# Second layer of a fused transformer: plain cross-attention and mixture routing in one block instead of two

## What was changed

The two blocks become one, `attend_and_route`, written out turn by turn (13 turns on TensorE) instead of by loops. Within a turn the engines serve different tile pairs: the attention of pairs n, n - 1 and n - 2, and the second normalisation, the transposes and the router's product of pairs that have left the attention. The attention's first normalisation moves from VectorE to ScalarE. The mask product is made in the first turn alone, with the mask loaded in the layer before. The two tiles of a pair share one maximum, one reciprocal and one set of waits; adding epsilon moves from VectorE to GpSimd as a second small operation before the power. Five gate products stand in turns 6, 8, 9, 10 and 12, two more ahead of the sums, nine behind; they use five banks instead of three, with the same widths and count. ScalarE's Silu for them still follows the routing's exponent. The experts' weights get a wait of their own in the experts' block.

```diff
-                l1_xattn(e, moe, x2, raw)
-                l1_ffn(e, moe, ffn, raw)
+                l1_layer(e, moe, ffn, x2, raw)
...
+                sp.dma_start(e.cs[:, 0, 0:CTX], d["causal"]).then_inc(e.loaded, 16)
+                e.loads += 16
...
+class PlainAttention:
...
+    def scores(self, pe, n):
+        e, s, both = self.e, self.e.s, BATCH * CTX
+        pe.wait_ge(s.hT_ready.sem, s.hT_ready.at(n))
+        pe.wait_ge(s.probs_ready.sem, s.probs_ready.at(n - 1))
+        if n == 0:
+            pe.wait_ge(s.mask_ready.sem, s.mask_ready.at(0))
+            for b in range(BATCH):
+                own = slice(b * both + b * CTX, b * both + (b + 1) * CTX)
+                pe.matmul(e.ps[self.SCORES][:, own], e.ident_bf[:], self.mask[:], start=b == 0, stop=False, skip_group_check=True)
+        for b in range(BATCH):
+            for ch in range(DCH):
+                mm = pe.matmul(e.ps[self.SCORES][:, b * both:(b + 1) * both], self.cT[:, n + b * TILES, ch, :], flat(e.ctxT[:, ch, :, :]),
+                               start=(n > 0 and (b, ch) == (0, 0)), stop=ch == DCH - 1, skip_group_check=True)
+        mm.then_inc(s.scores_psum.sem, 1)
...
+    def normal(self, act_, n):
+        e, s = self.e, self.e.s
+        act_.wait_ge(s.bias_ready.sem, s.bias_ready.at(0))
+        for b in range(BATCH):
+            t = n + b * TILES
+            c = e.nc.scalar.activation(self.c_all[:, t, :], e.x[:, t, :], ACT.Identity, scale=e.rstd[:, t:t + 1], bias=self.less_mean[:, t:t + 1])
+        c.then_inc(s.norm_ready.sem, 1)
...
+    def exp(self, act_, n):
+        e, s = self.e, self.e.s
+        act_.wait_ge(s.max_ready.sem, s.max_ready.at(n))
+        act_.wait_ge(s.mix_psum.sem, s.mix_psum.at(n - 2))
+        act_.wait_ge(s.ln_var.sem, s.ln_var.at(n - 2))
+        for b in range(BATCH):
+            at = b * (BATCH + 1) * CTX
+            ex = e.nc.scalar.activation(self.a[:, n % 2, b, :], e.ps[self.SCORES][:, at:at + CTX], ACT.Exp, bias=self.nmax[:, n % 2, b:b + 1],
+                                        accum_out=self.den[:, n % 2, b:b + 1])
+        ex.then_inc(s.probs_ready.sem, 1)
...
+    def maxima(self, v, n):
+        e, s = self.e, self.e.s
+        v.wait_ge(s.scores_psum.sem, s.scores_psum.at(n))
+        v.wait_ge(s.probs_ready.sem, s.probs_ready.at(n - 2))
+        wide = (BATCH + 1) * CTX
+        v.tensor_reduce(self.nmax[:, n % 2, :], e.ps[self.SCORES][:, 0:BATCH * wide].rearrange("p (b c) -> p b c", b=BATCH)[:, :, 0:CTX],
+                        AX.X, ALU.max, negate=True).then_inc(s.max_ready.sem, 1)
+
+    def reciprocals(self, v, dve, n):
+        s = self.e.s
+        v.wait_ge(s.probs_ready.sem, s.probs_ready.at(n))
+        self.divided[n] = dve.mark(v.reciprocal(self.rec[:, n % 2, :], self.den[:, n % 2, :]))
+
+    def add(self, v, dve, n):
+        e, s = self.e, self.e.s
+        v.wait_ge(s.mix_psum.sem, s.mix_psum.at(n))
+        v.wait_ge(dve.sem, self.divided[n])
+        for b in range(BATCH):
+            x = e.x[:, n + b * TILES, :]
+            added = dve.mark(v.scalar_tensor_tensor(x, e.ps[self.MIX + b][:, 0:D], self.rec[:, n % 2, b:b + 1], x, ALU.mult, ALU.add))
+        for b in range(BATCH):
+            v.wait_ge(dve.sem, added + 1 - BATCH + b)
+            bn = dve.mark(v.bn_stats(self.bn[:, n % 2, b, :], e.x[:, n + b * TILES, :]))
+        for b in range(BATCH):
+            v.wait_ge(dve.sem, bn + 1 - BATCH + b)
+            mv = v.bn_aggr(e.mean_var[:, n + b * TILES, :], self.bn[:, n % 2, b, :])
+        mv.then_inc(s.ln_var.sem, 1)
+
+    def rstd(self, p, pool, n):
+        e, s = self.e, self.e.s
+        p.wait_ge(s.ln_var.sem, s.ln_var.at(n))
+        var = by_pair(e.mean_var[:])[:, n, :, 1]
+        pool.link(p.tensor_tensor(var, var, e.zero_eps[:, 1:2].broadcast_to((P, BATCH)), ALU.add))
+        p.tensor_tensor(by_pair(e.rstd[:].unsqueeze(2))[:, n, :, 0], var, e.neg_half[:, 0:BATCH], ALU.pow).then_inc(s.ln_rstd.sem, 1)
+
...
+def attend_and_route(e, ctx, given, plan, *following):
+
+
+    nc, s, ps = e.nc, e.s, e.ps
+    dve, pool = e.chain["dve"], e.chain["pool"]
+    w_gate, w_down = given.weights
+    routing = Routing(e, ctx, "l1_route", given, plan, DROPPING_TILES, True)
+    routing.LOGITS = 6
+    c_all, cT, rows = plan.c_all, routing.cT, plan.rows
+    attention = PlainAttention(e, ctx, c_all, cT)
+    C_T = 5
+    HIDDEN = (7, attention.C_T, attention.SCORES, attention.MIX, C_T)
+    EARLY = {6: 0, 8: 1, 9: 2, 10: 3, 12: 4}
+    UP_TO_SUMS = 7
+    tile_at = lambda h: h // BATCH + h % BATCH * TILES
+    table_rows = by_pair(plan.table.rearrange("(t p) d -> p t d", p=P))
+    attention.begin()
+    begin(1, s.c_ready, s.cT_psum, s.cT_ready, s.hidden_psum, s.hidden_ready, s.ones_set, s.logits_psum, s.routed, s.sums_psum, s.prep_psum)
+    begin(2, s.placed)
+    with nc.Block(no_gpsimd_drain=True) as block:
+        @block.sync
+        def _(sp):
+            sp.wait_ge(e.loaded, attention.causal_loaded)
...
+        @block.gpsimd
+        def _(p):
+            pool.begin(p)
+            p.memset(given.router[:, :, EXPERTS:], 0.0)
+            p.memset(rows[:, ALL_TILES:ALL_TILES + ITEMS // (2 * GROUPS), :], 0.0).then_inc(s.ones_set.sem, 1)
+            for n in range(TILES):
+                attention.rstd(p, pool, n)
+
+        @block.tensor
+        def _(pe):
+            def transposes(n):
+                pe.wait_ge(s.c_ready.sem, s.c_ready.at(n))
+                pe.wait_ge(s.cT_ready.sem, s.cT_ready.at(n - 1))
+                for b in range(BATCH):
+                    for ch in range(DCH):
+                        at = b * D + ch * P
+                        mm = pe.transpose(ps[C_T][:, at:at + P], c_all[:, n + b * TILES, ch * P:(ch + 1) * P], e.ident[:])
+                mm.then_inc(s.cT_psum.sem, 1)
+
+            def logits(n):
+                pe.wait_ge(s.cT_ready.sem, s.cT_ready.at(n))
+                if n == 0:
+                    pe.wait_ge(e.loaded, e.loads)
+                    pe.wait_ge(s.ones_set.sem, s.ones_set.at(0))
+                for b in range(BATCH):
+                    mm = routing.logits(pe, n + b * TILES, n * BATCH + b)
+                return mm
+
+            def hidden(h):
+                if h >= len(HIDDEN):
+                    pe.wait_ge(s.hidden_ready.sem, s.hidden_ready.at(h - len(HIDDEN)))
+                elif h == 1:
+                    pe.wait_ge(s.hT_ready.sem, s.hT_ready.at(TILES - 1))
+                elif h == 2:
+                    pe.wait_ge(s.probs_ready.sem, s.probs_ready.at(TILES - 1))
+                elif h == 3:
+                    pe.wait_ge(s.ln_var.sem, s.ln_var.at(TILES - 1))
+                elif h == 4:
+                    pe.wait_ge(s.cT_ready.sem, s.cT_ready.at(TILES - 1))
+                for ch in range(DCH):
+                    mm = pe.matmul(ps[HIDDEN[h % len(HIDDEN)]], cT[:, tile_at(h), ch, :], w_gate[:, ch, :], start=ch == 0, stop=ch == DCH - 1)
+                mm.then_inc(s.hidden_psum.sem, 1)
+
+            for n in range(TILES + 5):
+                if 4 <= n < TILES + 4:
+                    transposes(n - 4)
+                if 2 <= n < TILES + 2:
+                    attention.probs_transposed(pe, n - 2)
+                if 1 <= n < TILES + 1:
+                    attention.scores(pe, n - 1)
+                if n < TILES:
+                    attention.transposes(pe, n)
+                if 5 <= n:
+                    of_logits = logits(n - 5)
+                if n == TILES + 4:
+                    of_logits.then_inc(s.logits_psum.sem, 1)
+                if 2 <= n < TILES + 2:
+                    attention.mix(pe, n - 2)
+                if n in EARLY:
+                    hidden(EARLY[n])
+            for h in range(len(EARLY), UP_TO_SUMS):
+                hidden(h)
+            routing.sums(pe)
+            for h in range(UP_TO_SUMS, ALL_TILES):
+                hidden(h)
+            routing.places(pe)
+
+        @block.scalar
+        def _(act_):
+            def copy_cT(n):
+                act_.wait_ge(s.cT_psum.sem, s.cT_psum.at(n))
+                nc.scalar.copy(by_pair(cT[:].rearrange("p t c k -> p t (c k)"))[:, n, :, :], ps[C_T].rearrange("p (b d) -> p b d", b=BATCH))\
+                  .then_inc(s.cT_ready.sem, 1)
+
+            attention.normal(act_, 0)
+            for n in range(TILES + 4):
+                if 4 <= n:
+                    copy_cT(n - 4)
+                if 2 <= n < TILES + 2:
+                    attention.copy_aT(act_, n - 2)
+                if 1 <= n < TILES + 1:
+                    attention.exp(act_, n - 1)
+                if n < TILES:
+                    attention.copy(act_, n)
+                if n + 1 < TILES:
+                    attention.normal(act_, n + 1)
+            routing.exponents(act_, TILES)
+            for h in range(ALL_TILES):
+                act_.wait_ge(s.hidden_psum.sem, s.hidden_psum.at(h))
```

(85 more changed lines are left out.)

441 lines of the change are left out of this document (268 added, 173 removed).

## The program it belongs to

```python
def _L1_xattn_ref(query, value):          # value: ctx, 2 x 64 x 256
    scores = jnp.einsum('bqd,bkd->bqk', query, value)
    causal_mask = jnp.tril(jnp.ones((Tq, Tv), dtype=bool))
    scores = scores - NEG_INF * (~causal_mask).astype(scores.dtype)
    weights = jax.nn.softmax(scores, axis=-1)
    return jnp.einsum('bqv,bvd->bqd', weights, value)

def _moe_forward(x, w_router, w_gate, w_down):
    xf = x.reshape(N, D)                                   # N = 2048, D = 256
    gates = jax.nn.softmax(xf @ w_router.T, axis=-1)       # 8 experts
    topk_gates, topk_idx = jax.lax.top_k(gates, 2)
    expert_mask = jax.nn.one_hot(topk_idx, 8, dtype=jnp.int32).sum(axis=1)
    capacity = math.ceil(N / 8 * 1.25)
    position_in_expert = jnp.cumsum(expert_mask, axis=0) - 1
    expert_mask = expert_mask * (position_in_expert < capacity)
    keep = jnp.take_along_axis(expert_mask, topk_idx, axis=1) > 0
    topk_gates = topk_gates * keep
    topk_gates = topk_gates / (topk_gates.sum(axis=-1, keepdims=True) + 1e-06)
    hidden = jax.nn.silu(xf @ w_gate.T)                    # 512 wide, shared
    combine = (topk_gates[:, :, None] * jax.nn.one_hot(topk_idx, 8)).sum(axis=1)
    for e in range(8):
        y = y + combine[:, e:e + 1] * (hidden @ w_down[e].T)

x = x + _L1_xattn_ref(_layernorm(x), ctx_1024)
x = x + _moe_forward(_layernorm(x), L1_ffn_w_router, L1_ffn_w_gate, L1_ffn_w_down)
```

## The kernel as it stood

| what | value |
|---|---|
| time, median of 3 runs | 1555.28 us (1550.56 to 1558.41) |
| profiled execution: time, span | 1556.09 us, 1554.2 us |
| busy share of the span: PE, VectorE (DVE), ScalarE (ACT), GpSimd (POOL) | 88%, 65%, 49%, 34% |
| stretch 859.4 to 899.0 us, attention's turns: PE busy, DVE busy, ACT busy, granted clock | 32.70, 28.37, 13.63 us of 39.60, 0.76 |
| stretch 899.0 to 915.0 us, routing's start: PE busy, DVE busy, granted clock | 10.73, 9.00 us of 16.00, 0.73 |
| stretch 915.0 to 925.0 us, first gate products: PE busy, granted clock | 10.00 us of 10.00, 1.00 |
| stretch 925.0 to 950.0 us, gate products and lists: PE busy, DVE busy, granted clock | 20.45, 16.84 us of 25.00, 0.97 |

### One profiled run, no edit

The page is one execution under the profiler, slowest core; times in us unless marked ns, Lnnn a source line. Parts: engine busy times, 40 slices in busy tenths (PEclk is TensorE's granted clock), DMA queues, the critical chain, the costliest instruction groups (busy, mean ns, idle before and its releaser), DMA issues. The chain is left out here.

```text
span 1554.2 us, 28801 instructions
## 1 busy us (share of the span) xinstructions
PE 1362.4 (88%) x9296; PEld 1069.5 (69%) x9297; DVE 1006.3 (65%) x2688; ACT 754.2 (49%) x1802; POOL 529.4 (34%) x593
## 2 busy tenths in 40 slices
PE   6878999999999999999999788979946699559993
PEld 4656787778777778878877555856634367449993
DVE  4366767767767777777774666548968689553223
ACT  2234646655665565565565334217646566213331
POOL 3322222222222233232322114725643534225551
PEclk9979999999999999999999788999978599869997
DMA  8000000000000000000000534453010000111224
GB/s 333 11 1 1 2 1 0 0 1 0 1 28 18 21 1 1 0 0 0 0 1 1 220 150 161 127 201 138 1 42 6 1 1 1 55 35 66 67 62 172
DMA packets 29790, 74.96 MB, mean 48 GB/s; under 512 B 7799, under 2 KB 13192, under 8 KB 27900
## 3 DMA queue, kind: packets, MB, share of 16 engines
q1 hardware_dynamic: 22876, 55.63, 9.7%
q0 software_dynamic: 6816, 18.14, 3.7%
HBM read 54.41 MB, written 20.88 MB: 48 GB/s over the span
## 5 line engine op out<-in xcount | busy, mean ns | idle before, releaser
L1150 PE MATMUL banks<-l_ffn_in_wqkv,l_ffn_hT 128*128 128x512 f32 x384 | 178.3, 601 | 0.0
L1233 PE MATMUL banks<-l_ffn_h2T,l_ffn_in_w 128*128 128x128 f32 x1408 | 175.9, 277 | 0.0
L1233 PEld LDWEIGHTS banks<-l_ffn_h2T,l_ffn_in_w 128*128 128x128 f32 x1408 | 167.1, 192 | 7.5 <-issue 5.9
L1362 ACT ACTIVATE l_ffn_work<-l_ffn_work,l_ffn_att_bias 128x256 f32<-128x256 f32 x256 | 126.4, 495 | 71.3 <-DVE l_ffn_att_bias L1518 71.3
L1391 ACT ACTIVATE l_ffn_gate<-banks,l_ffn_layer_cols 128x128 f32<-128x128 f32 x160 | 51.7, 364 | 185.9 <-PE banks L1233 170.8
L1084 POOL TENSOR_TENSOR l_ffn_rden_wide<-l_ffn_att_rden,ones 128x512 f32<-128x512 f32 x32 | 33.2, 1039 | 251.7 <-DVE l_ffn_att_rden L1529 251.7
L1150 PEld LDWEIGHTS banks<-l_ffn_in_wqkv,l_ffn_hT 128*128 128x128 f32 x384 | 68.1, 190 | 71.7 <-issue 71.6
L1241 PE MATMUL banks<-l_ffn_in_w,l_ffn_ff 128*128 128x256 f32 (+1 forms) x384 | 104.6, 388 | 0.0
L3091 POOL TENSOR_TENSOR L__probs<-L__probs,L__rec 128x1024 f32<-128x1024 f32 x32 | 60.8, 1901 | 91.7 <-DVE L__rec L3054 91.7
L1089 POOL TENSOR_TENSOR l_ffn_rstd<-l_ffn_ve,neg_half 128x1 f32<-128x1 f32 x32 | 20.2, 630 | 210.9 <-DVE l_ffn_ve L1555 210.9
L1399 ACT ACT_TABLE_LOAD x68 | 87.2, 1283 | 1.2
(11 more groups left out here) (455 smaller groups left out, 3323.1 us busy)
## 6 DMA issues: line engine op xcount, KB each, us to landing
l_plan_rows<-l_plan_pairs SPq DMA_DIRECT2D x16, 512.0 KB, 8.0
l_ffn_in_w<-in_L_w SPq DMA_DIRECT2D x2, 4096.0 KB, 18.0
l_ffn_in_down<-in_L_down SPq DMA_DIRECT2D x1, 4096.0 KB, 13.1
l_plan_pairs<-l_plan_rows SPq DMA_DIRECT2D x4, 1024.0 KB, 7.0
l_plan_table<-l_plan_rows SPq DMA_DIRECT2D x8, 512.0 KB, 2.8
l_ffn_in_wqkv<-in_L_wqkv SPq DMA_DIRECT2D x1, 3072.0 KB, 15.9
l_ffn_in_w<-in_L_w SPq DMA_DIRECT2D x4, 640.0 KB, 14.6
x_res<-in_x SPq DMA_DIRECT2D x4, 512.0 KB, 5.4
```

The costliest lines, as they stand in the source:

```text
L1150: mm = pe.matmul(ps[:, (Q, K, V)[n], :], hT[:, m.b, m.odd, ch, 1 - ch:P + 1 - ch], wqkv[:, bass.ds(m.layer, 1), ch, n * INNER:(n + 1) * IN ...
L1233: mm = pe.matmul(ps[:, HIDDEN[pair], to:to + P], w1[:, ch, at:at + P], h2T[:, ch, m.b, :], start=(j % 2, n, ch) == (0, 0, 0), stop=ch == D ...
L1362: ex = nc.scalar.activation(work[:, m.b, slot, :], work[:, m.b, slot, :], ACT.Exp, bias=bias[:, m.b, slot:slot + 1], scale=-1.0, accum_out ...
```

## Measured

Change in run time: -1.6%.

The kernel after takes 1528.57 us (median of 4 runs, 1527.64 to 1531.80) against 1555.57 us before (4 runs, 1550.56 to 1558.41): a ratio of 0.9839, 95% interval 0.9822 to 0.9857. Run again it took 1528.51 us (median of 5 runs, 1526.24 to 1532.37).

A forecast was written before the change was run, and what follows sets the result against it. The prediction took three serial pieces to bound the changed stretch: attention turns, routing from nothing, gate products behind the logits. Minus 11, minus 5 and plus 2 sum to minus 14, so 1541 us, range 1534 to 1550.

The forecast's parts named there:

- The tail after the attention: From the attention's last statistics to the last logits: only one pair remains, about 5 us instead of 16.1, minus 11.
- The gate products behind the logits: After the logits: eleven gate products remain instead of sixteen, about 23 us with the choices against 27.6, minus 5.
- The attention: Eight attention turns: earlier start wins about 1 us, but TensorE takes on work and the pipeline deepens, plus 2.
- The rival of the prediction: Attention turns grow 1.9 us to 6.9, second normalisation waiting for GpSimd: about 1556 us; chance of within 0.5% 0.11.

## Looking back

### Why the prediction was wrong

The forecast was 1541 us, 14 less than before, with a range of 1534 to 1550. Measured were 1528.57 us, 27.0 less. The direction was right, and two of the three terms came out as forecast: in the changed stretch the routing's start after the attention gave 10.6 us and the gate products 5.0. The attention was to cost 2 us and gave 6.4. The main cause of that miss is that the attention's turns before the change were held up by VectorE's loop itself, which the change writes out: with VectorE's eight turns alone written out and nothing else changed, the kernel before fell from 1555.8 to 1547.2 us, with those of all four engines from 1553.9 to 1544.4 us.

1. **The tail after the attention: forecast 11 us, right.** From the last statistics to the last logits 16.07 us became 5.43, a gain of 10.6. The estimate of 5 us for one remaining pair (rstd, the reciprocal standard deviation; normalisation, transposes, copy, logits) held. It left out that the fifth gate product stands in this pair's way, which makes up 1.1 of the 5.43 us; without gate products in the turns the tail is 4.36.
2. **The gate products behind the logits: forecast 5 us, right.** 27.63 us became 22.67, and as forecast the choices (6.2 us behind the logits) and nine products of 15.7 us set it, with 0.8 us between them. That is not what five products in the turns are worth, though: with all of them put back behind the logits the attention and the tail were 2.8 us shorter, so they bring 2.3 us net in the changed stretch. They take less from the turns than their 8.75 us because TensorE otherwise waits there, for instance 1.93 us for the last pair's normalisation.
3. **The attention: forecast plus 2 us, measured minus 6.4 (44.76 to 38.38). This step failed.** The prediction read the turn of 5.02 us as work that "VectorE, TensorE and their hand-overs share", and so let the added transposes, logits and gate products weigh more than what VectorE lost. Written out, the same turn of the kernel before takes 3.57 us. With TensorE's, ScalarE's and GpSimd's turns written out but VectorE's kept as a loop it stays at 5.03. So 1.45 us of each looped turn, six of the eight, was VectorE's control instructions for the loop's registers, waits and branch: 24 of them beside 14 working ones. The trace of before had shown a part of it: idle time of 0.39 us in front of the reciprocals and of 0.17 us before the second adding, put down to "issue", with no other engine named.
4. **The steps to the measured attention.** Written out it takes 35.78 us. Rewritten too, with instructions for both tiles of a pair and the first normalisation on ScalarE, but still ahead of the routing, it takes 30.35, and the turn falls from 3.57 to 2.82 us: with normalisation and tile-by-tile statistics put back on VectorE it is 3.10, and the other 0.47 us go with what no run put back by itself (one maximum and one reciprocal for a pair, the epsilon on GpSimd). Merging the routing's transposes, normalisation and logits into it brings it to 36.69 while the tail falls from 15.37 to 4.36 us, and the gate products bring it to 38.38. So a merged turn, at 3.49 us, is nearly a third shorter than a turn before and carries more. Against the written-out turns the merged attention is 2.6 us longer, close to the 2 us of the forecast; that is luck in part, for the rewriting gained 5.4 us and the merging cost 8.0, and the forecast sized neither.
5. **The rival of the prediction did not come.** It had turns grow to 6.9 us, because the second normalisation waits for two GpSimd operations. That wait exists, 0.70 to 0.85 us in a turn without a gate product, and is part of the turn: with VectorE's adding and statistics made 0.45 us longer, the turn grew by 0.45 to 3.94 us. But it is short of the 1.9 us per turn that the rival needs, and it can be used: the first normalisation moved back to VectorE fits into it, and the turn stays at 3.50 us.
6. **What is not placed.** The changed stretch gave 22.0 to 23.6 us of the 27.0. The first layer, with unchanged instructions apart from one small load, ended at 856.18 and 851.52 us in two profiles of the kernel before and at 853.40 and 856.68 in two of the kernel after, in the former with the granted clock at 830 to 835 us once 0.50 and once 1.00. The part from the experts' block to the end took 602.25 and 602.78 us before and 600.36 and 600.12 after; but the kernel before with its turns written out had 600.72, and why, no run tells. So 3 to 5 us of the gain stay open, which are also about what the rest of the program varies by.

A page's rule that bears on this: the Trainium skill, "Advanced Engine Details and Errata", section Sequencer and Instruction Queues, gives a compare-and-branch about 108 ns. The trace of the kernel before has 0.19 us from the loop's branch to VectorE's next instruction where it jumps back, and 0.08 where it does not, on either side of that figure; with one branch per turn that is about an eighth of the 1.45 us at most. The Trainium skill, "Runtime: NRT & Kernel Launch", section Instruction fetch mechanics, says that a taken branch out of the fetched window stalls the engine, and that this is one reason to unroll. Whether the 0.11 us between the two branches is such a stall, no run here shows. The turn's end, with the branch and four more control instructions, lost 0.47 us by the writing out, and the other 0.98 us went at places without a branch.

### What to carry to other kernels

Before costing a looped stage, count the control instructions of its busiest engine per turn and look for idle time that the trace puts down to "issue"; where they set the turn, writing the turns out is a gain of its own, ahead of any reordering, and here only that engine needed it. Count above all those that stand behind short working instructions. When a change rewrites loops as written-out turns, price that first and separately. Work moved under another stage costs little where that stage waits. Before work is moved to VectorE at the start of a stage, look at what GpSimd does at that time: here a normalisation beside a memset took 1.96 us instead of 0.41, and TensorE began 1.2 us later.

### What the runs showed of the hardware

- VectorE's 24 control instructions cost 0.060 us each on average, 1.45 us in a turn with 14 working instructions. Three of them behind an instruction of 0.16 us cost 0.25 us, three behind one of 0.41 us nearly nothing (0.33 us to the next working instruction against 0.32 without them). With the loop gone from VectorE the time fell by 0.5% (ratio 0.9950, 0.9930 to 0.9970); with the loops gone from the other three engines it did not move (0.9993, 0.9976 to 1.0010).
- The first turns ran at TensorE's lower clock, after a wait of 3.48 us in the kernel after and of 4.65 with the first normalisation on VectorE. A pair's scores took 2.07 us at a granted clock of 0.50 (1.2 GHz) and 1.06 at 1.00 (2.4 GHz). With that normalisation on VectorE the clock was 0.50 for 9.9 us from the first transposes, otherwise for about 5, and the first adding came 3.0 us later in the merged kernel (12.86 against 9.87 us) and 3.4 in the unmerged one.
- A normalisation on VectorE (128x256 f32) took 1.96 and 1.97 us in the two kernels where it began together with a memset of GpSimd (128x2048 f32, 1.80 and 1.85 us), and 0.41 us elsewhere.
- In the stretch of the attention the granted clock was 0.73 before and 0.91 after. The looped turn before the change did not depend on it: its VectorE rows repeat at 5.02 to 5.03 us throughout, with 0.50 to 1.00 granted in stretches of a turn's length.
